# Denominator spread and residual add on GpSimd, exponential in two halves, in the attention stage of a vision transformer layer

### What does this kernel compute?

```python
attn_grass = jnp.einsum('bhnd,bhmd->bhnm', qgr, kgr) ** 2 * grassman_scale
dots = jnp.einsum('bhnd,bhmd->bhnm', q, k)
a = jnp.concatenate([dots * scale, dots ** 2 * riem_scale, attn_grass], axis=1)
a = (a - bn_mean) * inv + bn_beta
a = jnp.einsum('oc,bcnm->bonm', conv_w, a) + conv_b   # mixes 3 x 8 score maps into 8
a = jax.nn.softmax(a, axis=-1)
out = jnp.einsum('bhnm,bhmd->bhnd', a, v)
h = h + out @ w_proj.T + b_proj
```

### What was edited?

The spread of the reciprocal denominators and the residual add go from VectorE to GpSimd. The exponential is two instructions, one for each bank of `ps_a`, each with its own sum; `mixed` waits for the first half before it writes the first bank, and for the second before the second. VectorE adds the two sums, and this and the reciprocal stand behind the copy of the weights to `pt` instead of between the two maxima of step 0. The exponential of step 0 waits for the added sums instead of the reciprocal.

```diff
-        sums = m.sb("sums", [P, NG])
+        sums = m.sb("sums", [P, 2, NG])
+        total = m.sb("total", [P, NG])
...
         @block.gpsimd
...
+            def spread_of(blk, after):
+                pool.wait_ge(rden_done.sem, rden_done.done(blk))
+                if after:
+                    pool.wait_ge(rd_mm.sem, rd_mm.done(blk - 1))
+                nc.gpsimd.tensor_tensor(spread[:], rden[:].unsqueeze(2).broadcast_to([P, NG, GS]),
+                                        mask[:].unsqueeze(1).broadcast_to([P, NG, GS]), ALU.mult).then_inc(spread_done.sem, 1)
+            def residual(blk):
+                pool.wait_ge(delta_done.sem, delta_done.done(blk))
+                nc.gpsimd.tensor_tensor(hs[:, ds(blk, 1), :], hs[:, ds(blk, 1), :], delta[:], ALU.add).then_inc(h_done.sem, 1)
             def body(blk, first, last):
                 for g in range(NG):
                     s = blk * NG + g
                     if not (last and g == NG - 1):
                         low_parts(s + 1, (g + 1) % 2, g or not first)
+                    if g == 0 and not first:
+                        spread_of(blk - 1, True)
+                    if g == 2 and not first:
+                        residual(blk - 1)
...
         @block.scalar
...
-                    act.wait_ge(rden_done.sem, rden_done.done(spread_of))
-                nc.scalar.activation(p[:, g % 2].rearrange("p (h n) -> p h n", h=2), ps_a[:], ACT.Exp, scale=1 / MX,
-                                     bias=bias[:, g % 2:g % 2 + 1], accum_out=sums[:, g:g + 1]).then_inc(p_done.sem, 1)
+                    act.wait_ge(total_done.sem, total_done.done(spread_of))
+                for mh in range(2):
+                    nc.scalar.activation(p[:, g % 2, mh * 512:(mh + 1) * 512], ps_a[:, mh], ACT.Exp, scale=1 / MX,
+                                         bias=bias[:, g % 2:g % 2 + 1], accum_out=sums[:, mh, g:g + 1]).then_inc(p_done.sem, 1)
...
         @block.vector
...
-            def denominators(blk, s):
-                dve.wait_ge(p_done.sem, p_done.done(s - 1))
-                nc.vector.reciprocal(rden[:], sums[:]).then_inc(rden_done.sem, 1)
-                dve.wait_ge(rden_done.sem, rden_done.done(blk))
-                nc.vector.tensor_tensor(spread[:], rden[:].unsqueeze(2).broadcast_to([P, NG, GS]),
-                                        mask[:].unsqueeze(1).broadcast_to([P, NG, GS]), ALU.mult).then_inc(spread_done.sem, 1)
+            def denominators(blk, s, blk_spread):
+                dve.wait_ge(p_done.sem, p_done.done(2 * s - 1))
+                nc.vector.tensor_tensor(total[:], sums[:, 0], sums[:, 1], ALU.add).then_inc(total_done.sem, 1)
+                dve.wait_ge(total_done.sem, total_done.done(blk))
+                if blk_spread:
+                    dve.wait_ge(spread_done.sem, spread_done.done(blk - 1))
+                nc.vector.reciprocal(rden[:], total[:]).then_inc(rden_done.sem, 1)
...
-                dve.wait_ge(delta_done.sem, delta_done.done(blk))
-                nc.vector.tensor_tensor(hs[:, ds(blk, 1), :], hs[:, ds(blk, 1), :], delta[:], ALU.add).then_inc(h_done.sem, 1)
...
                     maximum(s, g, 0)
                     if more:
                         low_dots(s + 1, (g + 1) % 2)
-                    if g == 0 and not first:
-                        denominators(blk - 1, s)
                     maximum(s, g, 1)
                     shift(s, g)
                     if g or not first:
                         weights_t(s - 1, (g - 1) % NG, blk if g == 1 and not first else None)
+                    if g == 0 and not first:
+                        denominators(blk - 1, s, True)
...
         @block.tensor
...
             def mixed(s, k, mh, start):
-                if mh == 0 and not start:
-                    pe.wait_ge(p_done.sem, p_done.done(s - 1))
+                if not start:
+                    pe.wait_ge(p_done.sem, p_done.done(2 * s - 2 + mh))
```

More of the change, by code:

```diff
@@ L755, in attention @@
         pt_done = m.count("pt_done")
+        total_done = m.count("total_done")
         rden_done = m.count("rden_done")
@@ L849, in body @@
                         low_parts(s + 1, (g + 1) % 2, g or not first)
+                    if g == 0 and not first:
+                        spread_of(blk - 1, True)
+                    if g == 2 and not first:
+                        residual(blk - 1)
             low_parts(0, 0, False)
             blocks(pool, body)
+            spread_of(NB - 1, True)
+            residual(NB - 1)
+            pool.wait_ge(h_done.sem, h_done.done(NB - 1))
         @block.scalar
@@ L984, in outputs, with residual @@
                                         rd[:].rearrange("p c (f i n) -> p (c f) i n", f=2, n=GS), ALU.mult).then_inc(ot_done.sem, 1)
-            def residual(blk):
+            def residual(blk, after):
                 dve.wait_ge(pj_mm.sem, pj_mm.done(blk))
+                if after:
+                    dve.wait_ge(h_done.sem, h_done.done(blk - 1))
                 nc.vector.tensor_tensor(delta[:].rearrange("p a (c n) -> p (a c) n", c=CK), ps_t[:, 4:6],
                                         b_proj[:].rearrange("p a (c n) -> p (a c) n", c=CK), ALU.add).then_inc(delta_done.sem, 1)
-                dve.wait_ge(delta_done.sem, delta_done.done(blk))
-                nc.vector.tensor_tensor(hs[:, ds(blk, 1), :], hs[:, ds(blk, 1), :], delta[:], ALU.add).then_inc(h_done.sem, 1)
             def body(blk, first, last):
@@ L1001, in body @@
                     if g == 2 and not first:
-                        residual(blk - 1)
+                        residual(blk - 1, True)
                     maximum(s, g, 0)
@@ L1015, in _ @@
             blocks(dve, body)
-            denominators(NB - 1, NB * NG)
             weights_t(NB * NG - 1, NG - 1, None)
+            denominators(NB - 1, NB * NG, True)
             outputs(NB - 1)
-            residual(NB - 1)
-            dve.wait_ge(h_done.sem, h_done.done(NB - 1))
+            residual(NB - 1, True)
         @block.tensor
@@ L1067, in transposed @@
             def transposed(s, g, second, blk):
-                pe.wait_ge(p_done.sem, p_done.done(s))
+                pe.wait_ge(p_done.sem, p_done.done(2 * s + 1))
                 if second:
```

### What does the profiler show before the change?

One profiled execution on the slowest core, in us unless ns is written; L12 is line 12 of the kernel. 1 busy time (PEld: TensorE's weight loads), 2 busy tenths in 40 slices (PEclk: granted clock), 3 DMA queues, 4 the chain that ended last, 5 costly groups with the idle time before them and its releaser, 6 DMA issues. The chain is left out here.

```text
span 6060.1 us, 132092 instructions
## 1 busy us (share of the span) xinstructions
PE 5561.3 (92%) x51718; PEld 3227.6 (53%) x51718; DVE 3977.9 (66%) x7081; ACT 3331.1 (55%) x4468; POOL 2412.5 (40%) x1397
## 2 busy tenths in 40 slices
PE   8716999999999999999999999999997999999999
PEld 5402555555455555455555555545554666666666
DVE  7774776767677676677767767767766555555554
ACT  2214665666666566566666656666653444544544
POOL 1233555555555555555555555555554000000000
PEclk9857999999999999999999999999998999999999
DMA  4635001000100100100000010010001000000000
GB/s 134 158 88 146 9 9 28 9 9 9 29 9 9 28 9 9 29 9 9 17 19 9 9 29 9 9 28 9 9 6 67 10 14 10 10 14 7 14 14 8
DMA packets 352209, 159.76 MB, mean 26 GB/s; under 512 B 291151, under 2 KB 332936, under 8 KB 346904
## 3 DMA queue, kind: packets, MB, share of 16 engines
q1 hardware_dynamic: 349640, 151.31, 10.6%
q0 software_dynamic: 1728, 6.29, 0.3%
q10 hardware_dynamic: 784, 1.41, 0.1%
HBM read 90.27 MB, written 51.90 MB: 23 GB/s over the span
## 5 line engine op out<-in xcount | busy, mean ns | idle before, releaser
L841 POOL TENSOR_TENSOR p_s_l<-p_dd,p_s_h 128x1024 f16<-128x1024 f32 x512 | 1091.9, 2133 | 1797.0 <-DVE p_s_h L947 1797.0
L884 ACT ACTIVATE p_p<-p_ps_a,p_bias 128x1024 f32<-128x1024 f32 x512 | 570.3, 1114 | 1399.2 <-DVE p_bias L960 1399.2
L1062 PE MATMUL p_ps_a<-p_s_h,p_mix_h 128*128 128x512 f16 x3072 | 1172.5, 382 | 31.9 <-ACT p_p L884 31.9
L1063 PE MATMUL p_ps_a<-p_s_h,p_mix_l 128*128 128x512 f16 x3072 | 1168.1, 380 | 0.0
L1064 PE MATMUL p_ps_a<-p_s_l,p_mix_h 128*128 128x512 f16 x3072 | 1167.7, 380 | 0.0
L843 POOL TENSOR_TENSOR p_s_l<-p_gg,p_s_h 128x1024 f16<-128x1024 f32 x512 | 1105.6, 2159 | 26.1 <-ACT p_gg L873 26.1
L951 DVE TENSOR_REDUCE p_mx<-p_ps_a 128x1 f32<-128x512 f32 x1024 | 705.0, 689 | 360.7 <-PE p_ps_a L1064 314.5
L947 DVE CAST p_s_h<-p_dd 128x1024 f16<-128x1024 f32 x512 | 356.4, 696 | 620.9 <-ACT p_dd L863 620.9
L1574 PE MATMUL p_ps_y<-p_w,p_g_hi 128*128 128x256 f16 x4096 | 682.9, 273 | 21.5 <-DVE p_o L1476 13.0
L1556 PE MATMUL p_ps_h<-p_x_hi,p_w 128*128 128x512 f16 x2048 | 646.0, 388 | 0.0
L976 DVE COPY p_pt<-p_ps_t 128x1024 f32<-128x1024 f32 x512 | 621.5, 1214 | 0.6 <-PE p_ps_t L1077 0.6
(11 more groups left out here) (168 smaller groups left out, 7282.6 us busy)
## 6 DMA issues: line engine op xcount, KB each, us to landing
p_q_bd<-parts_d SPq DMA_DIRECT2D x512, 64.0 KB, 2.4
qr_qt<-parts_d SPq DMA_DIRECT2D x32, 512.0 KB, 8.2
p_keys<-parts_d SPq DMA_DIRECT2D x64, 256.0 KB, 6.3
all_h<-p_hc SPq DMA_DIRECT2D x64, 128.0 KB, 2.0
v_d<-p_vs SPq DMA_DIRECT2D x64, 128.0 KB, 2.1
parts_d<-p_qt_hi SPq DMA_DIRECT2D x32, 256.0 KB, 3.3
parts_d<-p_qt_lo SPq DMA_DIRECT2D x32, 256.0 KB, 3.8
parts_d<-qr_hi SPq DMA_DIRECT2D x16, 512.0 KB, 5.7
```

Source lines behind the costliest of these rows:

```text
L841: nc.gpsimd.tensor_tensor(s_l[:, k, 1], dd[:], s_h[:, k, 1], ALU.subtract).then_inc(rl_done.sem, 1)
L884: nc.scalar.activation(p[:, g % 2].rearrange("p (h n) -> p h n", h=2), ps_a[:], ACT.Exp, scale=1 / MX, bias=bias[:, g % 2:g % 2 + 1], accu ...
L1062: pe.matmul(ps_a[:, mh], mix_h[:, kind], s_h[:, k, kind, mh], start=(kind == 0), stop=False)
L1063: pe.matmul(ps_a[:, mh], mix_l[:, kind], s_h[:, k, kind, mh], start=False, stop=False)
```

### What were the times without the change?

| | |
|---|---|
| median time | 6056.98 us |
| profiled execution, time / span | 6061.92 us / 6060.1 us |
| granted TensorE clock, mean | 0.969 |
| busy: PE, DVE, ACT, POOL | 92%, 66%, 55%, 40% |
| busy in 2000 to 2100 us: PE, DVE, ACT, POOL | 91.8%, 64.6%, 61.2%, 52.7% |
| ordinary step, first transpose to first transpose (2009.36 to 2016.08) | 6.72 us |
| step 2 of a block, the same (2066.11 to 2073.51) | 7.40 us |
| `all_h` add, L991 on DVE, 128x256 | 2.08 us |
| `s_l` subtraction on POOL, L841 and L843, 128x1024 | 2.13 and 2.16 us |
| exponential, L884 on ACT, 128x1024, and the read of its sum | 1.11 and 0.19 us |
| an activation of 128x512, L1344 on ACT | 0.69 us |
| matmuls of the weighted sum, L1089, 128 of them | 3.70 us |
| idle time of ACT before an exponential / of POOL before L841, ordinary step | 1.8 / 2.4 us |

### What was predicted before the run?

TensorE was taken to set the pace, at 6.72 us an ordinary step. Savings of 64 x (1.9 + 0.68) = 165 us gave 5892 us; as part might not come, the forecast was 5897 us, range 5872 to 5935.

### Faster or slower?

Run time went down by 2.8%.

| | before | after |
|---|---|---|
| median time | 6056.52 us (four runs) | 5887.46 us (5886.4 to 5889.31) |
| ratio, 95% interval | | 0.9722, 0.9705 to 0.9739 |
| profiled execution, span | 6060.1 us | 5884.8 us |
| mean granted TensorE clock | 0.969 | 0.969 |
| busy: PE, DVE, ACT, POOL | 5561, 3978, 3331, 2413 us | 5541, 3744, 3452, 2474 us |

The kernel is 169 us faster. TensorE's busy time is the same within 0.4%, so what went is nearly all idle time. Of the 63 distances from one block's weighted sum to the next one's, 52 are 61.49 to 61.51 us before, and 54 are 58.81 or 58.82 us after (of the others, seven in each kernel take in the loading of a new image's keys and are longer): 2.68 us a block, 64 blocks, 171.5 us. That is the whole of the change.

A forecast was written before the change was run, and what follows sets the result against it.

The forecast's parts named there:

- TensorE sets the pace and only its gaps count: Attention stage: matmuls follow almost without gap, 6.72 us an ordinary step; other engines count only where TensorE waits, twice per block.
- Step 0: the spread between the maxima costs 1.9 us a block: Step 0: VectorE's 2.07 us spread delays the weights' copy and so the weighted sum; on GpSimd, 1.9 us a block goes.
- Step 2: the residual add costs 0.68 us: Step 2: the 2.08 us add on VectorE delays the maxima, 7.40 us instead of 6.72; on GpSimd it delays nothing.
- The halved exponential brings close to nothing: Exponential in two halves: close to no gain, since in an ordinary step TensorE's own queue is later than the exponential.
- The halves cost ScalarE up to 0.45 us a step: ScalarE, each step: two 0.69 us activations plus a 0.19 us second read against 1.11 us whole; 1.8 us idle before each.
- the way to the slower side: ScalarE's 0.45 us makes GpSimd's low parts late every step: 512 x 0.4 us less 165 us, 6097 us; slower 0.04.
- Part may not come, by a lower clock: Whole kernel: part of the gain may be lost to a granted clock somewhat under 0.97 with a denser TensorE.

### Why was the prediction right?

The forecast was 5897 us, and 5892 us by its sum; measured were 5887 us. The main cause of the 169 us: twice in each block of eight steps VectorE stood for about 2.07 us in a small operation ahead of a maximum (the spread in step 0, the residual add in step 2), most of it waiting for GpSimd, and TensorE waited for what VectorE did behind it. Taking both operations out of that place brought the distance between the weighted sums of two blocks from 61.50 to 58.82 us, and 64 x 2.68 us are 171.5 us.

- **TensorE sets the pace and only its gaps count.** Right. The ordinary step of 6.72 us didn't move in any kernel, and TensorE's busy time hardly changed, 5541 against 5561 us.
- **Step 0: the spread between the maxima costs 1.9 us a block.** Right; with the spread alone on GpSimd 2.00 us a block went, 126 us in all. The term was 0.1 us too small, since it took the idle time in the trace (1.87 us), which is counted from the modelled end of a matmul; start to start, from the last scores to the weighted sum, it was 2.90 us before and 0.90 us after.
- **Step 2: the residual add costs 0.68 us.** Right to the hundredth: alone on GpSimd it took 0.68 us off each block, 44.5 us in all. The prediction took it from step lengths, and that was what made it right: the list of waits shows under 0.5 us a block there, since 0.14 us of the loss lies ahead of the scores and 0.55 us ahead of the next mix, start to start. The prediction gave the operations no price on GpSimd; they took 0.40 and 0.74 us there and held nothing up.
- **The halved exponential brings close to nothing.** Right in the full change: with the exponential made whole again the ratio was 0.9719 instead of 0.9722. The reading behind it held: 0.06 us from the end of the exponential to the weight load where TensorE waits for it, 0.13 us in an ordinary step, so there something else came last. The trace had put 0.42 us of idle time down to the exponential in ordinary steps; with the halves, read out half a microsecond earlier, the same 0.42 us stood there as "issue". With nothing moved, the halves alone made the kernel slower, 6084 instead of 6059 us: they won 0.18 us a block in step 2, but widened the gap of step 0 from 1.87 to 2.10 us, and behind the wider gap the weighted sum ran at a lower granted clock in 8 of 63 blocks of the profiled execution, 5.4 instead of 3.7 us. These falls are 13 us and the distance between the weighted sums, 0.05 us longer, is 3; some 8 us of the 24.5 stay unexplained.
- **The halves cost ScalarE up to 0.45 us a step.** Too high: from the start of the exponential to the start of the next activation went 1.34 us instead of 1.10, 0.24 us. In the full change it fell into ScalarE's idle time (1.62 us were left); GpSimd's low parts came 0.24 us later and still in time, so the way to the slower side wasn't taken. That was so because nothing of VectorE waited for GpSimd any more. In the kernel with the halves alone the spread and the residual add still did, and the same 0.24 us reached TensorE twice a block.
- **Part may not come, by a lower clock.** The gain came in full: the mean granted clock was 0.969 both times. This allowance of 5 us separates the forecast from the sum and wasn't needed.
- **What the prediction did not see**: it took the 2.07 us for the price of the spread on VectorE. With nothing moved to GpSimd, and reciprocal, spread and residual add only put behind the copy of the weights on VectorE, the spread took 0.29 us, the add 0.42 us, and the kernel 5889.6 us, ratio 0.9724. Another engine was not needed; another place was enough. The Trainium skill states the mechanism, in "SBUF — State Buffer", section "Who interferes with whom": a VectorE instruction with two inputs in SBUF contends with a GpSimd instruction that reads SBUF, since its second input comes through a read interface that the two engines share. The section calls the shared ports an exclusive lock and says that the order of issue decides which engine blocks. The traces agree: before, the spread ran from 2045.84 to 2047.91 us beside a GpSimd subtraction from 2045.62 to 2047.77 us, and ended 0.14 us after it; where GpSimd was idle it took 0.29 us. The other way round, a GpSimd subtraction issued while the residual add ran took 2.31 us instead of 2.14.

### What carries over to other kernels?

When a small operation takes as long as a large one on another engine, compare its shortest and its median duration before moving it: 0.29 against 2.06 us said that it waited inside, and a later place on the same engine was worth as much as another engine. Time that falls into one engine's idle time is harmless only while nothing critical waits for the engines behind it: ScalarE's 0.24 us cost nothing in the full change and 0.24 us twice a block with the halves alone. An idle time's label names a candidate, not the cause; check it against a place where that wait is real (0.06 us from the release to the start where TensorE really waited, 0.13 us in an ordinary step). Where one engine sets the pace, count its gaps per repetition by start-to-start distances: they gave the sum within 3 us of 169.

### What did the runs show of the hardware that was not expected?

- A VectorE instruction's recorded duration includes its wait for GpSimd, so this wait stands in no list of waits: 115.6 us of "busy" in 56 spreads became 17.3 us in 59.
- On GpSimd the same operations take 0.40 us (spread, 0.29 on a free VectorE) and 0.74 us (residual add, 0.42 on a free VectorE); durations on GpSimd are rough in this profile.
- A gap of TensorE can cost more than its length. With 1.5 to 1.9 us of idle time ahead of it the weighted sum ran at the full granted clock in all 63 cases inside the loop, 3.70 us each; with 2.10 us, in the kernel with the halves alone, 8 of 63 took 5.3 to 5.4 us at a mean granted clock of 0.68. So 0.24 us more idle time in step 0 cost some 13 us more in that execution.
- The length of that gap doesn't decide it alone. Behind the loop the last weighted sum follows idle times of 1.71, 1.71 and 1.32 us in five of the kernels' traces: in two of them it took 5.23 and 5.37 us (granted clock 0.70 in the first), in the other three 3.70 us. What makes the difference isn't shown.
